# Cross-attention scores with two heads in 64-row halves of the array, and row maxima from three of six products

**Profile.** One profiled execution on the slowest core, in us unless ns is written; L12 is line 12 of the kernel. 1 busy time (PEld: TensorE's weight loads), 2 busy tenths in 40 slices (PEclk: granted clock), 3 DMA queues, 4 the chain that ended last, 5 costly groups with the idle time before them and its releaser, 6 DMA issues. The chain is left out here.

```text
span 1216.5 us, 22468 instructions
## 1 busy us (share of the span) xinstructions
PE 1110.0 (91%) x8285; PEld 698.6 (57%) x8286; DVE 763.1 (63%) x1506; ACT 478.2 (39%) x664; POOL 306.3 (25%) x192
## 2 busy tenths in 40 slices
PE   3789999998859999999999999988999999999992
PEld 1456777676522333334333333267988888888881
DVE  5645544555849988888888887047645444444454
ACT  2333443343321566666666666833112211221120
POOL 2208999920400100100010010023630000000046
PEclk9899999999976999999999999987999999999996
DMA  6056777710283500610250000013951111111124
GB/s 201 1 198 208 240 243 244 239 69 2 100 177 52 68 2 2 75 21 2 35 62 2 1 2 1 1 69 148 425 183 51 44 51 43 52 44 51 36 83 143
DMA packets 59516, 111.70 MB, mean 92 GB/s; under 512 B 6013, under 2 KB 47934, under 8 KB 55998
## 3 DMA queue, kind: packets, MB, share of 16 engines
q1 hardware_dynamic: 56382, 102.46, 29.4%
q0 software_dynamic: 3072, 8.39, 2.1%
HBM read 66.40 MB, written 44.43 MB: 91 GB/s over the span
## 5 line engine op out<-in xcount | busy, mean ns | idle before, releaser
L868 DVE TENSOR_REDUCE mx_part<-p_ring 128x1 f32<-128x512 f32 (+4 forms) x640 | 333.8, 578 | 49.7 <-PE p_ring L784 31.8
L839 ACT ACTIVATE pw<-p_st 128x1024 f32<-128x1024 f32 (+4 forms) x296 | 258.0, 919 | 165.6 <-PE p_st L755 164.8
L784 PE MATMUL p_ring<-ks,qs 96*128 96x512 bf16 (+4 forms) x640 | 201.1, 355 | 22.5 <-DMA qs<-q_parts 13.8
L784 PEld LDWEIGHTS p_ring<-ks,qs 96*128 96x128 bf16 x640 | 58.9, 98 | 190.6 <-DVE mx_part L868 138.7
L755 PE MATMUL p_st<-qs,ks 98*128 98x512 bf16 (+4 forms) x592 | 158.5, 355 | 1.6 <-ACT pw L839 0.9
L772 PE MATMUL p_acc<-pw,vg 128*32 128x512 f32 (+4 forms) x1184 | 142.4, 553 | 2.5 <-POOL pw L854 2.0
L1433 ACT ACTIVATE h<-p_h 128x1024 f32<-128x1024 f32 x52 | 53.2, 1023 | 230.8 <-PE p_h L1047 230.8
L854 POOL TENSOR_SCALAR_AFFINE_SELECT pw<-pw 128x512 f32<-128x512 f32 (+1 forms) x52 | 33.0, 634 | 402.4 <-ACT pw L839 402.4
L1047 PE MATMUL p_h<-xT,w_sb 128*128 128x256 bf16 x1104 | 124.6, 273 | 1.4 <-DVE xT L1445 0.4
L1060 PE MATMUL p_y<-w_sb,xhl 128*128 x1104 | 124.3, 273 | 0.0
L1047 PEld LDWEIGHTS p_h<-xT,w_sb 128*128 x1104 | 106.8, 98 | 16.9 <-issue 4.0
(11 more groups left out here) (158 smaller groups left out, 1291.7 us busy)
## 6 DMA issues: line engine op xcount, KB each, us to landing
w_img<-whl SPq DMA_DIRECT2D x18, 1024.0 KB, 4.9
w_sb<-w_img SPq DMA_DIRECT2D x8, 2048.0 KB, 25.1
w<-in_L_ffn_routed_up SPq DMA_DIRECT2D x8, 1024.0 KB, 6.9
w<-in_L_ffn_routed_down SPq DMA_DIRECT2D x8, 1024.0 KB, 7.5
xb<-x_slots SPq DMA_DIRECT2D x26, 256.0 KB, 2.7
x_slots<-zeros SPq DMA_DIRECT2D x23, 256.0 KB, 3.3
y_slots<-ysb SPq DMA_DIRECT2D x23, 256.0 KB, 2.2
ks<-k_parts SPq DMA_DIRECT2D x24, 208.0 KB, 7.8
```

Of the source, the lines that this page charges most:

```text
L784: last = pe.matmul(bank[:, 0:w], qs[0:STACK, g % 2, h * T + i * P:h * T + (i + 1) * P], ks[0:STACK, g % 2, h * KT + k0:h * KT + k0 + w], s ...
L839: a.activation(pw[0:keys[j], n % PRING, 2 * pair:2 * pair + 2, off:CH], p_st[0:keys[j], pair, :, off:CH], ACT.Exp, scale=1.0 / 4.0).then_i ...
L868: v.reduce_max(mx_part[:, h * TPC + i % TPC, k0 // CH:k0 // CH + 1], bank[:, 0:w], AX_X).then_inc(s_taken, 1)
```

**Starting point.**

| quantity | us |
|---|---|
| median of 3 runs | 1221.04 |
| lowest, highest | 1220.87, 1222.23 |
| the profiled execution's own time | 1218.35 |
| its span | 1216.5 |
| TensorE busy | 1110.0 (91%) |
| VectorE busy | 763.1 (63%) |
| ScalarE busy | 478.2 (39%) |
| maxima on VectorE, L868 | 333.8 |
| exponentials on ScalarE, L839 | 258.0 |
| maxima products on TensorE, L784 | 201.1 |
| score products, L755 | 158.5 |
| value products, L772 | 142.4 |

**Computes.**

```python
q = (query @ Wq.T).reshape(B, Sq, H, dk).transpose(0, 2, 1, 3)   # H = 16, dk = 16
k = (key @ Wk.T).reshape(B, Sk, H, dk).transpose(0, 2, 1, 3)
v = (value @ Wv.T).reshape(B, Sk, H, dk).transpose(0, 2, 1, 3)
scores = jnp.einsum('bhqd,bhkd->bhqk', q, k) / jnp.sqrt(jnp.float32(dk))
causal = jnp.tril(jnp.ones((Sq, Sk), dtype=bool))
scores = jnp.where(causal[None, None], scores, jnp.float32(-1000000000.0))
p = jax.nn.softmax(scores, axis=-1)
x = jnp.einsum('bhqk,bhkd->bhqd', p, v)
```

**Patch.** Two heads form a pair, one in partitions 0 to 63 and one in 64 to 127. The six products become two stacks of three (48 rows each): the leading ones, with the two rows of the maximum, and the fine ones. The maxima use the leading stack only. A unit is now a pair of heads in two banks, reduced by one VectorE operation; the ring holds two such pairs of banks in place of three single banks. A step's scores are two accumulated matmuls per head, in a ring of three single banks, with one exponential per head. The triangular mask is added by two matmuls per head of 64 rows each. The stacks are loaded by twice as many DMAs of half the rows.

```diff
-Q_PARTS = (0, 0, 0, 1, 1, 2)
-K_PARTS = (0, 1, 2, 0, 1, 0)
-STACK = len(Q_PARTS) * DK
+LEAD_TERMS = ((0, 0), (1, 0), (0, 1))
+FINE_TERMS = ((0, 2), (1, 1), (2, 0))
+STACK = len(LEAD_TERMS) * DK
+PAIRS2 = GH // 2
+ROWS2 = 64
...
-    PRING, RING = 4, 3
+    PRING, RING, SRING = 4, 2, 3
...
-        p_st = m.pb("p_st", [P, 2, 2, CH], F32, st)
-        p_ring = m.pb("p_ring", [P, RING, CH], F32, st)
+        p_st = m.pb("p_st", [P, SRING, CH], F32, st)
+        p_ring = m.pb("p_ring", [P, RING, 2, CH], F32, st)
...
-                    if n >= 1:
-                        pe.wait_ge(s_exp, 2 * n + pair - 1)
-                    for h in (0, 1):
-                        hh = 2 * pair + h
-                        last = pe.matmul(p_st[0:keys[j], pair, h, off:CH],
-                                         ks[:, g % 2, hh * KT + j * P:hh * KT + j * P + keys[j]],
-                                         qs[:, g % 2, hh * T + c * CH + off:hh * T + (c + 1) * CH],
-                                         start=True, stop=True)
-                    last.then_inc(s_st, 1)
+                    for e in range(2):
+                        x = GH * n + 2 * pair + e
+                        if x >= SRING:
+                            pe.wait_ge(s_exp, x - SRING + 1)
+                    kcols = slice(pair * KT + j * P, pair * KT + j * P + keys[j])
+                    qcols = slice(pair * T + c * CH + off, pair * T + (c + 1) * CH)
+                    for e in range(2):
+                        x = GH * n + 2 * pair + e
+                        pe.matmul(p_st[0:keys[j], x % SRING, off:CH],
+                                  ks[e * ROWS2:e * ROWS2 + STACK + 2, g % 2, kcols],
+                                  qs[e * ROWS2:e * ROWS2 + STACK + 2, g % 2, qcols], start=True, stop=False)
+                    for e in range(2):
+                        x = GH * n + 2 * pair + e
+                        pe.matmul(p_st[0:keys[j], x % SRING, off:CH],
+                                  kf[e * ROWS2:e * ROWS2 + STACK, g % 2, kcols],
+                                  qf[e * ROWS2:e * ROWS2 + STACK, g % 2, qcols],
+                                  start=False, stop=True).then_inc(s_st, 1)
...
-                    last = pe.matmul(bank[:, 0:w], qs[0:STACK, g % 2, h * T + i * P:h * T + (i + 1) * P],
-                                     ks[0:STACK, g % 2, h * KT + k0:h * KT + k0 + w], start=True, stop=not diag)
+                    for e in range(2):
+                        last = pe.matmul(banks[:, e, 0:w],
+                                         qs[e * ROWS2:e * ROWS2 + STACK, g % 2, pair * T + i * P:pair * T + (i + 1) * P],
+                                         ks[e * ROWS2:e * ROWS2 + STACK, g % 2, pair * KT + k0:pair * KT + k0 + w],
+                                         start=True, stop=not diag)
                     if diag:
-                        last = pe.matmul(bank[:, i * P - k0:w], m.identb[:], m.mask[:, 0:w - (i * P - k0)],
-                                         start=False, stop=True)
+                        for part, (eye, tri) in enumerate(((m.identb, m.mask), (m.eye_turned, m.mask_turned))):
+                            for e in range(2):
+                                rows = slice(e * ROWS2, (e + 1) * ROWS2)
+                                last = pe.matmul(banks[:, e, i * P - k0:w], eye[rows, :],
+                                                 tri[rows, 0:w - (i * P - k0)], start=False, stop=(part == 1))
...
-                    for pair in range(2):
-                        a.wait_ge(s_st, 2 * n + pair + 1)
-                        a.activation(pw[0:keys[j], n % PRING, 2 * pair:2 * pair + 2, off:CH],
-                                     p_st[0:keys[j], pair, :, off:CH], ACT.Exp, scale=1.0 / 4.0).then_inc(s_exp, 1)
+                    for h in range(GH):
+                        x = GH * n + h
+                        a.wait_ge(s_st, x + 1)
+                        a.activation(pw[0:keys[j], n % PRING, h, off:CH], p_st[0:keys[j], x % SRING, off:CH],
+                                     ACT.Exp, scale=1.0 / 4.0).then_inc(s_exp, 1)
...
-                        v.reduce_max(mx_part[:, h * TPC + i % TPC, k0 // CH:k0 // CH + 1], bank[:, 0:w],
+                        v.reduce_max(mx_pairs[:, pair, :, i % TPC, k0 // CH], p_ring[:, e % RING, :, 0:w],
                                      AX_X).then_inc(s_taken, 1)
```

More of the change, by code:

```diff
@@ L58 @@
 AHEAD = 4
-UNITS = [[(i, h, k, min(CH, min(P * (i + 1), S_CTX) - k)) for i in range(TPC * c, TPC * (c + 1)) for h in range(GH)
+UNITS = [[(i, h, k, min(CH, min(P * (i + 1), S_CTX) - k)) for i in range(TPC * c, TPC * (c + 1)) for h in range(PAIRS2)
           for k in range(0, min(P * (i + 1), S_CTX), CH)] for c in range(NC)]
@@ L76, in vector_work @@
     def vector_work(x):
-        return UNITS[CHUNKS[x[1]][1]][x[2]][3] + 64 if x[0] == "unit" else 600
+        return 2 * UNITS[CHUNKS[x[1]][1]][x[2]][3] + 96 if x[0] == "unit" else 600
     total = sum(vector_work(x) for x in stream)
@@ L553, in cross_projection_phase @@
         s_ln, s_pow, s_xn = m.sem("ln2_stats", st), m.sem("ln2_pow", st), m.sem("xn2_ready", st)
-        s_one, s_zero = m.sem("ones_set", st), m.sem("constants_set", st)
+        s_one, s_zero = m.sem("ones_set", st), m.sem("masks_zeroed", st)
+        s_turned = m.sem("masks_cut", st)
         s_tr, s_rT = m.sem("transposed2", st), m.sem("rT2_ready", st)
@@ L573, in stored @@
                     sp.wait_ge(s_st[n % 2], 16 * (n // 2 + 1))
+                for par in range(2):
+                    for e in range(2):
+                        sp.dma_start(m.ks[e * ROWS2 + STACK:e * ROWS2 + STACK + 2, par, :], m.ones_rows[:]
+                                     ).then_inc(m.s_ones, 16)
                 for n in range(NC + 1):
@@ L588, in _ @@
             def _(g):
+                for a in (m.mask, m.mask_turned, m.eye_turned):
+                    g.memset(a[:], 0.0).then_inc(s_zero, 1)
                 for c in range(NC):
                     layernorm_power(g, m, s_ln, s_pow, c)
+                g.wait_ge(s_zero, 3)
                 g.wait_ge(s_pow, NC)
[L593 to L596, removed]
                 g.affine_select(out=m.mask[:], in_=m.mask[:], compare_op=ALU.is_ge, fill=NEG, base=0,
-                                pattern=[[-1, P]], channel_multiplier=1).then_inc(s_one, 1)
+                                pattern=[[-1, P]], channel_multiplier=1).then_inc(s_turned, 1)
+                for e in range(2):
+                    rows = slice(e * ROWS2, (e + 1) * ROWS2)
+                    for n, (const, op, fill) in enumerate(((m.mask_turned, ALU.is_ge, NEG), (m.eye_turned, ALU.not_equal, 1.0))):
+                        g.wait_ge(s_turned, 2 * e + n + 1)
+                        g.affine_select(out=const[rows], in_=const[rows], compare_op=op, fill=fill, base=ROWS2 * (1 - e),
+                                        pattern=[[-1, P]], channel_multiplier=1).then_inc(s_turned, 1)
             @block.scalar
@@ L693, in key_stack @@
 def key_stack(sp, m, g):
[L695 to L698, removed]
-def query_stack(sp, m, g, first, end, sem):
[L703 to L706, removed]
+    for terms, stack in ((LEAD_TERMS, m.ks), (FINE_TERMS, m.kf)):
+        for r, (_, part) in enumerate(terms):
+            heads = m.k2_parts[part, g * GH:(g + 1) * GH, :, 0:KT].rearrange("(m e) k t -> e k m t", e=2)
+            for e in range(2):
+                sp.dma_start(stack[e * ROWS2 + r * DK:e * ROWS2 + (r + 1) * DK, g % 2, :]
+                             .rearrange("k (m t) -> k m t", m=PAIRS2), heads[e]).then_inc(m.s_stack[g % 2], 16)
+def query_stack(sp, m, g, first, end, sem):
+    for terms, stack in ((LEAD_TERMS, m.qs), (FINE_TERMS, m.qf)):
+        for r, (part, _) in enumerate(terms):
+            heads = m.q2_parts[part, g * GH:(g + 1) * GH, :, first:end].rearrange("(m e) k t -> e k m t", e=2)
+            for e in range(2):
+                sp.dma_start(stack[e * ROWS2 + r * DK:e * ROWS2 + (r + 1) * DK, g % 2, :]
+                             .rearrange("k (m t) -> k m t", m=PAIRS2)[:, :, first:end], heads[e]).then_inc(sem, 16)
+TAIL_DMAS = 2 * (len(LEAD_TERMS) + len(FINE_TERMS))
+STACK_DMAS = 2 * TAIL_DMAS
 def cross_attention_phase(nc, m, v2, ctx2):
-    PRING, RING = 4, 3
+    PRING, RING, SRING = 4, 2, 3
     entries, ranges = cross_schedule()
@@ L724, in cross_attention_phase @@
     with ExitStack() as st:
-        qs, ks = m.qs, m.ks
+        qs, ks, qf, kf = m.qs, m.ks, m.qf, m.kf
         pw = m.sb("pw", [P, PRING, GH, CH], F32, st)
@@ L748, in transposed_scores @@
                     _, rho, g, c, j, off = steps[n]
+                    if pair == 0 and n == 0:
+                        pe.wait_ge(m.s_ones, 16 * 4)
                     if pair == 0 and n in FIRST_OF:
-                        pe.wait_ge(s_rows[rho % 2], 16 * (rho // 2 + 1))
-                    if n >= 1:
-                        pe.wait_ge(s_exp, 2 * n + pair - 1)
-                    for h in (0, 1):
```

(80 more changed lines are left out.)

**After the run.** Slower: a run takes 5.2% more time than it did.

The kernel takes 1286.63 us (median of four runs, 1278.47 to 1289.61) against 1221.18 us before: the ratio is 1.052, with a 95% interval of 1.048 to 1.057, so it is slower by about 65 us. The prediction was 1236 us, in a range of 1200 to 1265: the direction holds, the size does not. The profiled execution after has a span of 1285.7 us.

The account below looks back on a forecast made before the run. TensorE was the limit before; afterwards the three score banks, not any engine's sum, bound the step. Full steps +12 us, narrower +5, end +4, start -6 gave +15, so 1236 us, range 1200 to 1265.

Parts of the forecast that it names:

- this chain: In full-width steps, the second pair's score products wait for the first head's exponential, as a pair needs two of three banks free.
- Two heads' products run side by side in the row halves: TensorE, maxima's products: they halve, four per step becoming two slots of 0.21 us each; otherwise some 1330 us.
- VectorE's pair operation saves one fixed part, about 0.15 us: VectorE's maxima: one operation per pair of heads saves about 0.15 of 1.37 us.
- ScalarE loses the fixed part, but is not the limit: Exponentials: one of 1.023 us per pair becomes two of 0.594, 2.38 us per step; 2.7 us per step stays possible.
- With three banks a full step takes 3.26 us, against 3.15 before, so +12 us over 112 of them: Full-width steps: products, exponential, second pair, later ring work and values follow in series; only the first pair's ring work is hidden.
- Perhaps 5 us on the 36 narrower steps: Steps below full width: perhaps +5 us over 36 of them.
- The end without maxima loses about 4 us to the same chain: Last stretch, where ScalarE was busy 30.24 of 40 us: about 4 us lost to the wait on three score banks.
- The start, where VectorE alone sets the pace, gains about 6 us: Start of the kernel, taken as limited by VectorE alone: about 6 us gained.
- the strongest case for a faster kernel: Full steps overlap better, falling to about 2.9 us; 112 give back 28 us, 1193 us in all; faster had chance 0.30.

**Why the direction was right and the size wrong.**

The main cause of the 65 us is shown: the change takes one of the four PSUM banks from the transposed scores, and with three banks a pair of heads must wait for the first exponential of the pair just before it. Changing only that in the kernel before, four banks to three with one exponential per head, gives 1281.53 us, against 1219.39 for the kernel before beside it: 62 us, at nearly the same granted clock (0.951 to 0.960 on the mean of an execution, 0.957 to 0.961 before). Taking one exponential per head is not what costs: with four banks, row halves and maxima of one head each, one or two heads per exponential gave 1213.71 and 1211.3 us. And giving the fourth bank back, in that kernel with one exponential per head, took it from 1322.23 to 1213.71 us, though part of this is a lower clock with three banks (0.920 to 0.938).

The prediction named this chain and had its direction, for the reason that the runs show. What failed is the price of it, above all on the full-width steps. Step by step:

- *Two heads' products run side by side in the row halves.* Right. Two took 0.39 us where two full-height ones took 0.59, and the maxima's products fell from 201.1 to 113.5 us of TensorE's busy time. The Trainium skill, TensorE: Matmul & The Clock Gate, section Part 3: Packing small matmuls, says that matmuls placed in different tiles of the array run concurrently; the trace agrees, with these 0.39 us.
- *VectorE's pair operation saves one fixed part, about 0.15 us.* Right: 1.224 us for 1,024 columns, from two of 0.685.
- *ScalarE loses the fixed part, but is not the limit.* Right: its exponentials went from 258.0 to 290.8 us of busy time, and with four banks one or two heads per exponential made no difference beyond a few microseconds.
- *With three banks a full step takes 3.26 us, against 3.15 before, so +12 us over 112 of them.* This is the step that failed. Over the 111 intervals from one step's first exponential to the next that begin with a full step, the mean went from 2.98 to 3.43 us: +0.45 a step in place of +0.11, and +50 us in all. Both ends were mis-sized. The 3.15 before was the length of one step, read from a timeline; the mean is 2.98, since steps carry unequal shares of ring work (row maxima and transpositions) and TensorE was the limit, so a step with less of it was shorter: 13 full steps in a row, from 563.7 us on, took from 2.29 to 3.29 us. That is 19 us. The 3.26 after has its links where they were put (one step was 3.20 us long, and the median is 3.23), but some steps are far longer, up to 5.39 us at full clock, and the mean of 3.43 is another 19 us. Most of the 50 us is not the clock's: over the 84 full steps from 426.5 to 733.8 us before, and from 424.8 to 774.1 after, the granted clock was 1.00 in both, and the mean went from 3.03 to 3.37 us, +29 us.
- *Perhaps 5 us on the 36 narrower steps.* They went from 73.2 to 94.4 us, +21. The links of the chain shrink less than the width: an exponential of 128 columns took 0.275 us, one of 512 columns 0.594.
- *The end without maxima loses about 4 us to the same chain.* Right in kind, and far too small: from the last start of a chunk's maximum to the last exponential it was 36.4 us before (756.7 to 793.1) and 60.4 after (799.5 to 859.9). These 24 us lie within the +50 and +21 above and do not come on top. Without ring work a full step took 2.1 us on the mean before (1.96 and 2.27 in the first rows below), as TensorE had less to do, and 2.98 after, as the chain stays: about 10 us over twelve steps. Part of the rest was not in the prediction at all: from 800 to 830 us the granted clock was 0.50. A full step there took 4.70 us (825.62 to 830.32), against 2.98 at full clock behind it (833.49 to 836.47). The rows tell start, length, engine, line and operation; the kernel before comes first:

```profile
770.28 1.03 PE L755 MATMUL p_st<-qs,ks 98*128 98x512 bf16 x4
772.24 1.34 PE L755 MATMUL p_st<-qs,ks 98*128 98x512 bf16 x4
774.51 1.04 PE L755 MATMUL p_st<-qs,ks 98*128 98x512 bf16 x4
```

```profile
825.62 0.61 PE L780 MATMUL p_st<-qs,ks 50*128 50x512 bf16 x2
828.46 1.93 PE L801 MATMUL p_acc<-pw,vg 128*32 128x512 f32 x8
830.32 0.57 PE L780 MATMUL p_st<-qs,ks 50*128 50x512 bf16 x2
...
833.49 0.39 PE L780 MATMUL p_st<-qs,ks 50*128 50x512 bf16 x2
835.47 1.06 PE L801 MATMUL p_acc<-pw,vg 128*32 128x512 f32 x8
836.47 0.39 PE L780 MATMUL p_st<-qs,ks 50*128 50x512 bf16 x2
```

  By these two lengths the 30 us at half clock cost about 11 (30 times 1.72 over 4.70), an estimate; no run took the clock alone away.
- *The start, where VectorE alone sets the pace, gains about 6 us.* The number came out, by luck: the first exponential came at 382.5 us in place of 387.8, but the stretch of maxima before it was no shorter. The first maximum itself started 6.1 us earlier, and from it to the first exponential it took 28.1 us, from 27.3 before. Nor was VectorE alone the limit before: from 360 to 380 us TensorE was busy for 18.39 us and VectorE for 19.23. What made it start earlier stays open. Before and after (first and last start behind the three durations):

```profile
L868 DVE TENSOR_REDUCE mx_part<-p_ring x640: 201/681/694, 360.5 to 756.5; 128x1 f32<-128x512 f32 x136, 128x1 f32<-128x128 f32 x8, 128x1 f32<-128x256 f32 x8, 128x1 f32<-128x384 f32 x8
L905 DVE TENSOR_REDUCE mx_part<-p_ring x320: 272/1225/1228, 354.4 to 799.2; 128x2 f32<-128x1024 f32 x136, 128x2 f32<-128x256 f32 x8, 128x2 f32<-128x512 f32 x8, 128x2 f32<-128x768 f32 x8
```

That the chain overlaps and the step falls to 2.9 us, the strongest case for a faster kernel, did not come about with three banks. With four it nearly did: with row halves, maxima of one head each and one exponential per head the mean full step was 2.95 us, but the kernel before had 2.98 already. The saved TensorE time does not show there: the maxima's products, now of one head each, still took 196.0 us, against 201.1. Whether paired maxima and four score banks together would gain more was not tried: with the bank of the value sums they need nine banks, where the kernel before and the change use eight.

**What to carry to other kernels.**

Two products that run side by side filled two PSUM banks at once here, so count the banks of every ring before counting the matmul time saved: a ring in which the producer must wait for the consumer of the pair just before it turns a throughput limit into a latency chain. Here one bank was worth 62 us in the kernel before, and 108 us, part of it a lower clock, in the one with row halves. When a change moves a loop from an engine's limit to a chain, take the loop's mean length before from the whole stretch, not from one iteration, and price narrow iterations with their fixed parts. A stretch where every engine has room, and two of them list each other as releaser (here TensorE and ScalarE, with TensorE busy for 63.16 of 80 us), is the mark of such a chain.

**What the runs showed of the hardware.**

A lighter TensorE load did not lower the clock by itself: in the kernel after it was busy for 271.94 of the 340 us from 440 to 780, at a granted clock of 1.00. Yet at 800 us, behind 10 us with 7.13 us busy, it fell to half, the 1.2 GHz level, and stayed there for 30 us although the engine was busy for 24.66 of them (the number behind the busy times is the granted clock):

```profile
440.00:780.00 340.00, 271.94 (x2579) 86.84 (x2580) 247.69 (x294) 220.76 (x451) 24.73 (x39) 1.00 0.13 19
790.00:800.00 10.00, 7.13 (x59) 1.91 (x55) 7.53 (x9) 6.62 (x13) 0.00 (x0) 1.00 0.00 1
```

Nor does the busy time alone tell where it falls: in the kernel with maxima of one head each and three score banks it fell to half at 562 us, behind 10 us with 8.68 busy.

The return to full clock at the start of the maxima differs between kernels that do the same work there. With four score banks, maxima of one head each and one exponential per head (first row) the clock was full from 400 us on, with one exponential per pair (second row) only 0.71 on the mean, though TensorE was as busy:

```profile
400.00:428.00 28.00, 25.40 (x205) 9.33 (x203) 26.09 (x53) 15.36 (x35) 2.54 (x4) 1.00 0.09 14
```

```profile
400.00:428.00 28.00, 26.60 (x158) 9.27 (x155) 21.82 (x42) 12.22 (x13) 0.84 (x2) 0.71 0.25 35
```

The profiled execution of the second took 1221.78 us at a mean granted clock of 0.946, and its other four 1210.56 to 1212.49 at 0.958 to 0.959. That the clock made these 10 us is likely, but only the one execution has a trace.
